# Hidden rows split straight from PSUM, and attention as a pipeline over three rows with one ring of eight banks

### What is the reference?

```python
# attention, one head of width 256, causal
q = x @ w_q; k = x @ w_k; v = x @ w_v            # x is the normalised stream
scores = where(causal, (q @ k.T) / sqrt(256), -inf)
y = softmax(scores) @ v
# experts: 8 experts, 2 a token, capacity 80 a row and expert, C = 256, H = 1024
probs = softmax(x @ Wr); topk_probs, topk_experts = top_k(probs, 2)
...
h = relu(einsum('ebnc,ech->ebnh', buf, W1) + b1)
y = einsum('ebnh,ehc->ebnc', h, W2) + b2
out = sum over the two experts of y_tok * keep * p
```

### What was edited?

In the expert stages ScalarE writes the ReLU straight to `hT_hi`. VectorE adds the bias and takes the maximum with 0 in place, in the PSUM bank, and subtracts `hT_hi` from that to get `hT_lo`. Both go by halves of 320 columns where VectorE went by tiles of 640. The buffer `h` is gone, and a bank is free again when `hT_lo` is written (before: when ScalarE had written `h`).

```diff
         t_mm, t_hi, t_lo = Count(sem("t_mm"), TJ), Count(sem("t_hi"), TJ), Count(sem("t_lo"), TJ, ahead=1)
-        h_mm, h_ev = Count(sem("h_mm"), NH * HN), Count(sem("h_ev"), NH * HN, ahead=1)
-        h_hi, h_lo = Count(sem("h_hi"), NH), Count(sem("h_lo"), NH, ahead=1)
+        h_mm, h_hi = Count(sem("h_mm"), NH * HN), Count(sem("h_hi"), NH * HN)
+        h_full, h_lo = Count(sem("h_full"), NH * HN), Count(sem("h_lo"), NH * HN, ahead=1)
...
-                    pe.wait_ge(h_ev.sem, h_ev.at(turn, job - 3))
+                    pe.wait_ge(h_lo.sem, h_lo.at(turn, job - 3))
                     for c in range(NC):
                         ws, rs = slice(m * P, (m + 1) * P), slice(n * HW, (n + 1) * HW)
...
         def relu(act, turn, par, m):
+
             for n in range(HN):
                 job = m * HN + n
-                act.wait_ge(h_lo.sem, h_lo.at(turn, m + 1 - HB))
                 act.wait_ge(h_mm.sem, h_mm.at(turn, job + 1))
-                act.activation(h[:, m % HB, n * HW:(n + 1) * HW], hbank[:, job % 4, 0:HW], ACT.Relu,
-                               bias=b1[:, par, m:m + 1]).then_inc(h_ev.sem, 1)
-
-        def split_hidden(dve, turn, m):
-            dve.wait_ge(h_ev.sem, h_ev.at(turn, (m + 1) * HN))
-            dve.tensor_copy(hT_hi[:, m, :], h[:, m % HB, :]).then_inc(h_hi.sem, 1)
-            dve.wait_ge(h_hi.sem, h_hi.at(turn, m + 1))
-            dve.tensor_tensor(hT_lo[:, m, :], h[:, m % HB, :], hT_hi[:, m, :].bitcast(F32),
-                              ALU.subtract).then_inc(h_lo.sem, 1)
+                act.activation(hT_hi[:, m, n * HW:(n + 1) * HW], hbank[:, job % 4, 0:HW], ACT.Relu,
+                               bias=b1[:, par, m:m + 1]).then_inc(h_hi.sem, 1)
+
+        def split_hidden(dve, turn, par, m):
+
+            for n in range(HN):
+                job = m * HN + n
+                bank, at = hbank[:, job % 4, 0:HW], slice(n * HW, (n + 1) * HW)
+                dve.wait_ge(h_hi.sem, h_hi.at(turn, job + 1))
+                dve.tensor_scalar(bank, bank, b1[:, par, m:m + 1], 0.0, ALU.add, ALU.max).then_inc(h_full.sem, 1)
+                dve.wait_ge(h_full.sem, h_full.at(turn, job + 1))
+                dve.tensor_tensor(hT_lo[:, m, at], bank, hT_hi[:, m, at].bitcast(F32),
+                                  ALU.subtract).then_inc(h_lo.sem, 1)
 
...
                 pe.wait_ge(y_part.sem, y_part.at(turn, r - 1))
                 for m in range(NH):
                     if r == 0:
-                        pe.wait_ge(h_lo.sem, h_lo.at(turn, m + 1))
+                        pe.wait_ge(h_lo.sem, h_lo.at(turn, HN * (m + 1)))
                     bank, rs = ybank[:, (par + r) % 2, 0:C], slice(r * P, (r + 1) * P)
                     pe.matmul(bank, hT_hi[:, m, rs], w2_hi[:, par, m, :], start=(m == 0), stop=False)
...
 
 
+A_RING = (("P1", 1), ("P2", 1), ("P3", 1), ("O0", 1), ("O1", 1), ("O2", 1), ("O3", 1), ("T0", 0), ("T1", 0),
+          ("Q0", 0), ("Q1", 0), ("K0", 0), ("K1", 0), ("RT0", 1), ("RT1", 1), ("S0", 0), ("S1", 0), ("RL", 1),
+          ("S2", 0), ("S3", 0), ("RP", 1), ("P0", 0), ("V0", 0), ("V1", 0))
+A_ACT = (("V1", 1), ("P1", 1), ("P2", 1), ("P3", 1), ("Q0", 0), ("Q1", 0), ("K0", 0), ("K1", 0), ("RT0", 1),
+         ("RT1", 1), ("S0", 0), ("S1", 0), ("S2", 0), ("V0", 0), ("S3", 0), ("P0", 0))
...
+        def job_bank(pe, row, job):
+
+            other, freed = ring_mm.before(row, job, BANKS)
+            if freed is not None:
+                wait_taken(pe, other, freed)
+            return bank_of(job)
 
```

```diff
         def add_attention(dve, row, par, i):
-            dve.wait_ge(exp_ready.sem, exp_ready.at(row, i + 1))
-            dve.reciprocal(inverse[:, i:i + 1], total[:, i:i + 1]).then_inc(inv_ready.sem, 1)
+            wait_taken(dve, row, f"S{i}")
+            dve.reciprocal(inverse[:, par, i:i + 1], total[:, par, i:i + 1]).then_inc(inv_ready.sem, 1)
+            if i == 0:
+                dve.wait_ge(x3_ld[par].sem, x3_ld[par].at(row, 16 - 8 * par))
+                dve.sem_inc(held, 1)
             dve.wait_ge(inv_ready.sem, inv_ready.at(row, i + 1))
-            dve.wait_ge(x3_st.sem, x3_st.at(row - 1, 16))
-            dve.wait_ge(o_mm.sem, o_mm.at(row, i + 1))
-            dve.scalar_tensor_tensor(x3[:, i, :], obank[:, i % 2, 0:C], inverse[:, i:i + 1], x2[:, par, i, :],
-                                     ALU.mult, ALU.add).then_inc(x3_ready.sem, 1)
-
-
...
+        def route_read(dve, row):
+            done = r.steps
+            wait_product(dve, row, "RL")
+            dve.tensor_copy(r.logits[:], r.lbank[:, 0:NT * E].rearrange("p (j e) -> p j e", e=E)).then_inc(dve_took.sem, 1)
+            wait_taken(dve, row, "RL")
+            dve.sem_inc(done.sem, 1)
+            route_choose(dve, r, row)
+
+        def route_place(dve, row, par):
+            route_shares(dve, r, row)
+            wait_product(dve, row, "RP")
+            places = r.pbank[:, 0:NT * E].rearrange("p (j e) -> p j e", e=E).unsqueeze(2).to_broadcast([P, NT, K, E])
+            dve.tensor_tensor(r.mpos[:], r.mask[:], places, ALU.mult).then_inc(dve_took.sem, 1)
+            wait_taken(dve, row, "RP")
+            dve.sem_inc(r.steps.sem, 1)
+            route_finish(dve, r, row, par)
+
...
+                def one_turn(turn, par):
+                    if runs(turn - 1):
+                        projected(act, turn - 1, 1 - par, "V", 1)
+                        probs_turned(act, turn - 1, 1)
+                        probs_turned(act, turn - 1, 2)
+                        probs_turned(act, turn - 1, 3)
+                    if runs(turn):
+                        turned_high(act, turn, par, 0)
+                        turned_high(act, turn, par, 1)
+                        projected(act, turn, par, "Q", 0)
+                        projected(act, turn, par, "Q", 1)
+                        projected(act, turn, par, "K", 0)
+                        projected(act, turn, par, "K", 1)
+                    if runs(turn - 1):
+                        route_turned(act, turn - 1, 0)
+                        route_turned(act, turn - 1, 1)
+                    if runs(turn):
+                        probs(act, turn, par, 0)
+                        probs(act, turn, par, 1)
+                    if runs(turn - 1):
+                        route_exp(act, r, turn - 1)
+                    if runs(turn):
+                        probs(act, turn, par, 2)
+                        projected(act, turn, par, "V", 0)
+                        probs(act, turn, par, 3)
+                        probs_turned(act, turn, 0)
+
+                turns(act, one_turn)
...
+                def one_turn(turn, par):
+                    if runs(turn):
+                        take_stats(dve, turn, par)
+                    if runs(turn - 1):
+                        add_attention(dve, turn - 1, 1 - par, 0)
+                        add_attention(dve, turn - 1, 1 - par, 1)
+                    if runs(turn):
+                        take_norm(dve, turn, par)
+                    if runs(turn - 1):
+                        add_attention(dve, turn - 1, 1 - par, 2)
+                        add_attention(dve, turn - 1, 1 - par, 3)
+                    if runs(turn):
+                        turned_low(dve, turn, par, 0)
+                        turned_low(dve, turn, par, 1)
+                    if runs(turn - 1):
+                        route_stats(dve, turn - 1, 1 - par)
+                        route_norm(dve, r, x3[:, 1 - par], turn - 1, 1 - par)
+                    if runs(turn):
+                        row_max(dve, turn, par, 0)
+                    if runs(turn - 1):
+                        route_read(dve, turn - 1)
+                    if runs(turn):
+                        row_max(dve, turn, par, 1)
+                        row_max(dve, turn, par, 2)
+                        row_max(dve, turn, par, 3)
+                    if runs(turn - 1):
+                        route_place(dve, turn - 1, 1 - par)
+
+                turns(dve, one_turn)
...
-                def one_row(row, par):
-                    scores(pe, row, 0)
-                    scores(pe, row, 1)
-                    if not is_row(row, 0):
-                        route_logits(pe, r, row - 1)
-                    qkv(pe, row, 2 * NC)
-                    if not is_row(row, 0):
-                        route_places(pe, r, row - 1)
-                    turn_probs(pe, row, 0)
-                    scores(pe, row, 2)
-                    qkv(pe, row, 2 * NC + 1)
-                    turn_probs(pe, row, 1)
-                    values(pe, row, 0)
-                    turn_probs(pe, row, 2)
-                    scores(pe, row, 3)
-                    values(pe, row, 1)
-                    values(pe, row, 2)
-                    turn_probs(pe, row, 3)
-                    if not is_row(row, B - 1):
-                        for c in range(NC):
-                            turn(pe, row + 1, c)
-                    values(pe, row, 3)
```

(212 more changed lines are left out.)

270 lines of the change are left out of this document (77 added, 193 removed).

### Where does the old version spend its time?

The page is one execution under the profiler, slowest core; times in us unless marked ns, Lnnn a source line. Parts: engine busy times, 40 slices in busy tenths (PEclk is TensorE's granted clock), DMA queues, the critical chain, the costliest instruction groups (busy, mean ns, idle before and its releaser), DMA issues. The chain is left out here.

```text
span 3434.7 us, 54203 instructions
## 1 busy us (share of the span) xinstructions
PE 3009.1 (88%) x17168; PEld 2332.1 (68%) x17184; DVE 2425.9 (71%) x3701; ACT 1763.7 (51%) x3332; POOL 2235.8 (65%) x1403
## 2 busy tenths in 40 slices
PE   6899989999899998999857999896888876898988
PEld 2565655556555565556547889896767766898988
DVE  2888888888888888888855666664566654666674
ACT  3666666656666566665534444442333333444443
POOL 3878978888788887888855555562233335555554
PEclk9999999999999999999978999998999997999999
DMA  4321221112211122111144434342112214343442
GB/s 127 105 96 40 76 77 64 51 39 76 77 62 52 40 76 77 63 52 40 70 155 125 121 86 112 96 110 38 54 60 63 70 57 129 86 109 98 99 109 46
DMA packets 184203, 273.14 MB, mean 80 GB/s; under 512 B 35686, under 2 KB 156171, under 8 KB 175813
## 3 DMA queue, kind: packets, MB, share of 16 engines
q1 hardware_dynamic: 148676, 227.92, 20.5%
q0 software_dynamic: 35328, 42.76, 7.1%
HBM read 188.89 MB, written 94.72 MB: 83 GB/s over the span
## 5 line engine op out<-in xcount | busy, mean ns | idle before, releaser
L599 POOL TENSOR_TENSOR dbu<-du,bb 128x1024 f32<-128x1024 f32 x512 | 1199.1, 2360 | 153.5 <-DVE hs L738 148.7
L738 DVE TENSOR_TENSOR_SCAN hs<-da,dbu 128x1024 f32<-128x1024 f32 x512 | 1150.8, 2279 | 103.7 <-ACT da L686 36.3
L686 ACT ACTIVATE da<-delta 128x512 f32<-128x512 f32 x1024 | 570.2, 595 | 292.1 <-DVE hs L738 277.2
L838 PEld LDWEIGHTS yT<-ident,hs 128*128 128x128 f32 x4096 | 483.4, 146 | 168.0 <-issue 133.6
L838 PE MATMUL yT<-ident,hs 128*128 128x128 f32 x4096 | 540.6, 281 | 22.0 <-DVE hs L738 22.0
L1306 POOL TENSOR_TENSOR ffn_w_lo<-ffn_w,ffn_w_hi 128x512 fp32r<-128x512 f32 x256 | 373.8, 1479 | 132.1 <-ACT ffn_w_hi L1301 131.5
L1382 PE MATMUL ffn_ybank<-ffn_w_hi,ffn_hT_hi 128*128 128x256 f32 x1280 | 392.2, 306 | 74.2 <-DVE ffn_hT_lo L1370 74.2
L1383 PE MATMUL ffn_ybank<-ffn_w_lo,ffn_hT_hi 128*128 128x256 f32 x1280 | 378.0, 295 | 0.0
L1384 PE MATMUL ffn_ybank<-ffn_w_hi,ffn_hT_lo 128*128 128x256 f32 x1280 | 377.4, 295 | 0.0
L1352 PE MATMUL ffn_hbank<-ffn_rowsT_hi,ffn_w_hi 128*128 128x320 f32 x1024 | 321.8, 314 | 24.7 <-ACT ffn_h L1363 22.5
L1382 PEld LDWEIGHTS ffn_ybank<-ffn_w_hi,ffn_hT_hi 128*128 128x128 f32 x1280 | 260.9, 204 | 90.0 <-DVE ffn_hT_lo L1370 90.0
(11 more groups left out here) (233 smaller groups left out, 5243.3 us busy)
## 6 DMA issues: line engine op xcount, KB each, us to landing
bb<-b_rows SPq DMA_DIRECT2D x64, 1024.0 KB, 4.6
ffn_w<-L_ffn_W SPq DMA_DIRECT2D x64, 1024.0 KB, 10.1
slots<-empty SPq DMA_DIRECT2D x40, 530.0 KB, 6.7
ffn_rows<-slots SPq DMA_DIRECT2D x32, 662.5 KB, 5.1
xt<-L_attn_a_x SPq DMA_DIRECT2D x16, 512.0 KB, 3.9
x<-L_attn_a_x SPq DMA_DIRECT2D x16, 512.0 KB, 3.9
x_after_mamba<-x SPq DMA_DIRECT2D x16, 512.0 KB, 3.0
a_x<-x_after_mamba SPq DMA_DIRECT2D x16, 512.0 KB, 5.0
```

The source lines that it names most:

```text
L599: pool.tensor_tensor(dbu[:, s % DEEP], du[:, dt, :].unsqueeze(1).to_broadcast([P, SN, T]), bb[:, q * SN:(q + 1) * SN, :], ALU.mult).then_i ...
L686: ins = act.activation(da[:, s % 2, i, :], delta[:, par, dt, :], ACT.Exp, scale=-float(q * SN + i + 1))
L738: dve.tensor_tensor_scan(flat[0], flat[1], flat[2], 0.0, ALU.mult, ALU.add).then_inc(scanned.sem, 1)
L838: mm = pe.matmul(yT[:, j * P:(j + 1) * P], hs[:, s % DEEP, i, j * P:(j + 1) * P], k.ident[:], start=False, stop=(q == QS - 1 and i == SN - ...
```

### How fast was the old version?

| | |
|---|---|
| median of 3 runs | 3438.0 us |
| the profiled execution, its own time | 3436.78 us |
| its span in the profile | 3434.7 us |
| TensorE matmuls busy | 3009.1 us (88%) |
| VectorE busy | 2425.9 us (71%) |
| GpSimd busy | 2235.8 us (65%) |
| ScalarE busy | 1763.7 us (51%) |
| first expert stage's first products | about 1.80 to 2.37 ms |
| attention | about 2.37 to 2.85 ms |
| second expert stage's first products | about 2.85 to 3.42 ms |

### What was expected?

TensorE was taken to set the pace in expert stages and attention, idle for a tenth. From 3438 us, 67 for the experts and 3 for attention were subtracted, giving 3368 us, 8 in 10 between 3335 and 3405.

### What happened to the run time?

Faster: a run takes 3.3% less time than it did.

The kernel after takes 3324.55 us (median of 4 runs, 3320.98 to 3328.4) against 3439.27 us before; the ratio is 0.9669, with a 95% interval of 0.9652 to 0.9686. It is 3.3% faster; the forecast was 3368 us, and its lower bound of 3335 us was missed by 10 us.

A forecast was written before the change was run, and what follows sets the result against it.

The forecast's parts named there:

- VectorE's two steps on the bank are nearly independent of GpSimd: Expert stages: reading PSUM, the split takes 2.1 us a hidden tile, 16.7 a turn, nearly regardless of GpSimd.
- The strongest way to slower: Expert stages: GpSimd holds half of 16 subtractions a turn by 1.0 us, giving about 3600 us; slower had chance 0.07.
- Their price, estimated at 0.49 us each: Expert stages: each VectorE operation of 320 columns on PSUM, estimated from 0.685 us for 512 columns.
- The wait that is left, 0.7 us a turn of 3.1: Expert stages, ahead of the second product: VectorE ends at 18.2 us, TensorE needs the last tile at about 17.5.
- The sum for the experts, 67 us: Expert stages: 2.1 us of TensorE's wait saved in each of 32 turns.
- one price a matmul, 0.14 us: Expert stages: TensorE's time a matmul, from 491.24/3508, used to time when it needs the last tile.
- Attention, 3 us: Attention, 16 rows: 8 us saved by shorter waits, most of it taken back at the pipeline's ends, 3 us counted.
- the three new waits: Attention: new TensorE waits summing to 3.1 us a row, against 3.6 of old ones.
- from the turned row to its projection: Attention: ScalarE's copy and VectorE's subtraction stand open there, a wait of about 1.5 us a row.
- The norm behind two sends: Attention: the first norm now stands behind two sends, a new wait of about 1 us a row.
- the router's transposes: Attention: a new wait of about 0.6 us a row.
- Filling and draining: Attention: starting and ending the three-row pipeline takes back most of the 8 us saved, leaving 3 us.

The follow-up runs named there:

- The experts' part alone: Kernel before with only the expert-stage changes (ReLU to `hT_hi`, both VectorE steps on the bank), attention as before: 3345.94 us against 3434.57, ratio 0.9738.
- the new attention alone: Kernel before with only the attention changes (ring, order of turns, second copies), experts as before: 3413.35 us, ratio 0.9938.
- a wait of 73 us put back by other means: Kernel with only the expert-stage changes, plus seven extra VectorE operations a turn ahead of late half tiles' splits: 3434.93 us, ratio to the kernel before 0.999.

### Why was the prediction partly right and where it failed?

The main cause of the measured outcome: before, VectorE's cast and subtraction of the hidden rows were held up by GpSimd's tensor operations on the weights, and TensorE waited 74 us for them ahead of the second product; after, both steps have at most one operand in SBUF, and the wait is 0.7 us. The experts' part alone made the kernel 89 us faster, of 115; the new attention alone made it 21 us faster. Two runs show the cause from both sides. With GpSimd's operations cut to 8 columns and nothing of the change made, the kernel before took 3314.3 us instead of 3434.6. With a wait of 73 us put back by other means into the experts' part of the change, it took 3434.9 instead of 3345.9 us. Finer pieces were not the cause: with the split in halves but still from SBUF the kernel took 3516.8 us, against 3434.6 us before.

The page "SBUF — State Buffer" of the Trainium skill, section "Who interferes with whom", has the rule: a VectorE instruction with two SBUF inputs contends with a GpSimd instruction that reads SBUF, casts can contend too in the modes that take both ports, and one with at most one SBUF input outside those modes does not. The traces agree on all three: a subtraction with both inputs in SBUF took 0.83 or 1.80 us and up to 3.6 us, a cast 0.49 or up to 2.5 us, and of the two operations that read PSUM the subtraction never took more than 0.49 us and the bias with maximum never more than 0.56 us.

Step by step:

- VectorE's two steps on the bank are nearly independent of GpSimd: right. The strongest way to slower had the subtraction, which still reads one operand from SBUF, held by GpSimd; that did not happen, as its longest of 512 took 0.493 us.
- Their price, estimated at 0.49 us each: right for the subtraction (0.491), low for the bias and maximum (0.550). The two overlap a little: in the timeline a half follows the last after 0.99 us (2962.72 and 2963.71), 15.8 us for the 16 of a turn where 16.7 was counted.
- The wait that is left, 0.7 us a turn of 3.1: too small, and in the wrong place. Nothing is left ahead of the second product, but the wait for banks grew from 24.7 to 43.0 us, and that is 1.3 us in each of 32 turns. The two waits together fell from 98.9 to 43.7 us, 1.7 us a turn, where 2.1 was counted. (3.1 less 0.7 is 2.4; the sum used 2.1 and gave no reason for the rest.)
- The sum for the experts, 67 us, was the first step that failed: with their part alone the kernel was 89 us faster. The sum counted waits only. TensorE's busy time was taken at one price a matmul, 0.14 us, the same before and after, so that its change stood at nothing without a reason. It fell by 29.5 us (3009.1 to 2979.6), 0.9 us a turn, and 1.7 + 0.9 = 2.6 us a turn is 83 of the 85 us by which the span fell (3434.7 to 3349.3).
- Two things of opposite sign stand behind these 29.5 us. The price of before held slow matmuls: the granted clock fell to 0.50 for some microseconds at 12 places in 510 us of the second expert stage. With GpSimd's operations cut to 8 columns it fell at no place in 390 us, and the busy time was 2949.1 us, 60 us less. The change gave half of that back, 30.5 us. Of it, 19 us are in the line of matmuls that meets the release of a bank (321.6 against 340.6 us, its durations added up), since VectorE frees a half tile's bank only each 0.99 us. Why the clock fell before stays open: with the 73 us of wait put back as one gap a turn, the busy time rose by 9 us only.
- Attention, 3 us, was the second step that failed: with its part alone the kernel was 21 us faster, and in the two traces a row takes 25.3 instead of 27.1 us. Of the three new waits that the sum set against 3.6 us of old ones, one was right: from the turned row to its projection 20.2 us in 12 turns (1.7 each, 1.5 forecast). The norm behind two sends was to cost 1.0 us a row and cost 0.5 us in 12 turns together, and the router's transposes 0.6 us a row and cost 2.6 us together. So the new waits are 2.0 us a turn and not 3.1. In the timeline of the kernel after, the norm comes in time: TensorE is busy with the values of the row before for 4.48 us, VectorE ends the norm at 2546.61 us, just as they end, and the row is turned from 2546.66 us on:

```profile
2542.15 4.48 PE L1795 MATMUL a_ring<-a_v,a_prT 128*128 128x256 f32 x20
2546.66 1.09 PE L1750 MATMUL a_ring<-ident,a_xn 128*128 128x128 f32 x8
```

```profile
2545.19 1.42 DVE L146 TENSOR_SCALAR a_xn<-a_x,a_norm_ln 128x256 f32<-128x256 f32 x4
```

- Filling and draining was to take 5 of the 8 us that attention saves, most of it. The 5 us were right: from the trace it takes 4.6 us (the stretch ahead of the first turned row 20.6 to 23.8 us, the stretch behind the last 71.2 to 72.6 us). But the rows between save 26.5 us, and not 8.

The direction and the cause were forecast, and both sizes were too small: for the experts because the change of TensorE's busy time had no term, for attention because two of three new waits, priced at 1.0 and 0.6 us a row, measured 0.04 and 0.2.

### What carries over to other kernels?

When a VectorE operation has two very different durations in one trace, look at what GpSimd does at that time before splitting or shortening it: here smaller pieces made it worse (3517 us against 3435), and moving one operand to PSUM made it steady, although the steady split takes longer than the old one does beside a quiet GpSimd (2.0 against 1.3 us a tile). When a wait goes, TensorE's busy time may move too: here it held slow matmuls, and their price is better read from a stretch at full clock. And free a buffer early: the bank that is now held until VectorE is done gave back 18 us of the gain in waits and 19 us in longer matmuls.

### What did the runs show of the hardware that was not expected?

TensorE's granted clock falls to 0.50 (1.2 of 2.4 GHz) for some microseconds after gaps in its work, but the length of the gaps does not tell when. In the kernel before (length, busy time of TensorE's matmuls and weight loads, VectorE, ScalarE, GpSimd, granted clock, DMA share, GB/s):

```profile
3028.10:3031.00 2.90, 1.11 (x6) 0.88 (x6) 2.83 (x5) 0.00 (x0) 1.15 (x1) 0.97 0.00 0
3031.00:3034.00 3.00, 2.51 (x12) 2.22 (x11) 2.40 (x4) 0.47 (x1) 0.00 (x0) 0.50 0.00 0
```

Here gaps of 0.30 and 1.72 us were followed, just before 3031 us, by the fall to half clock, and a third gap of 0.49 us lay in the slow stretch. With the old wait's sum put back by extra operations of VectorE, one gap of 2.22 us was not followed by a fall, while another of 2.24 us in the same run (to 2892.19 us) was (the same view by single microseconds, TensorE's matmuls only):

```profile
3028.00:3029.00 1.00, 0.00 (x0) 1.00 0.00 0
3029.00:3030.00 1.00, 0.00 (x0) 1.00 0.00 0
3030.00:3031.00 1.00, 0.87 (x7) 1.00 0.00 0
3031.00:3032.00 1.00, 1.00 (x11) 1.00 0.00 0
```

Counted by such single microseconds in the second expert stage (clock lost is the sum of 1 less the granted clock), the clock fell at 12 places in 510 us of the kernel before (27 us lost), at 3 in 490 us with the old wait put back (5 us), as without it (the experts' part alone, 3 in 450 us), and in every turn with the split in halves (51 us in 550), where in one turn the gaps are four of 0.5 to 1.2 us close together and the clock fell in the third. So several gaps close together seem to cost more clock than one of the same sum; no run tested this by itself, and it stays open, as does whether the other engines' work at that time has a part in it.

The next limit stands in the trace of the kernel after. In one turn in the timeline, in the order of time:

```profile
2940.59 0.63 ACT L1299 ACTIVATE ffn_w_hi<-ffn_w 128x512 fp32r<-128x512 f32 x1 [2.43 <-DMA ffn_w<-L_ffn_W]
2941.13 0.93 ACT L1361 ACTIVATE ffn_hT_hi<-ffn_hbank,ffn_b 128x320 fp32r<-128x320 f32 x2
...
2941.67 0.56 DVE L1370 TENSOR_SCALAR ffn_hbank<-ffn_hbank,ffn_b 128x320 f32<-128x320 f32 x1 [1.31 <-ACT ffn_hT_hi L1361]
...
2942.81 0.41 PE L1350 MATMUL ffn_hbank<-ffn_rowsT_hi,ffn_w_hi 128*128 128x320 f32 x1 [1.25 <-DVE ffn_hT_lo L1372]
```

In this turn the bank wait that is left begins at a load: ScalarE stands 2.43 us at a weight that has not landed, the ReLUs queued behind it are late, VectorE is late by 1.31 and TensorE by 1.25 us. TensorE has 28 such waits for VectorE in 32 turns, 40.8 us in all. The fixed order of this program carries the wait for a DMA over to work that does not need it. That a load issued earlier would take it away was not tried.
